# Where in the unit the second-norm rows and the keys are turned, in which PSUM bank, and when the router products come

## What was changed

In `body_steps`, `n2tr` leaves the third block of the unit and comes behind the transposes of the same unit. `kvtr` and `kvsplit` leave the third block and come behind the transposes of the unit before, the one at whose head their `rope` stands. `logits` stays in the unit after that of `n2tr` and comes at the end of the second block instead of in the third, behind output products instead of ahead of them. In the loop's regions both turns now write bank 6, which the context product also uses, instead of taking their turn in banks 3 to 5.

```diff
             if j == 1 and (t + 1 < NU or not last):
                 s.append(("qsplit", t + 1))
-            if j == 2:
-                if keys_at(1) is not None:
-                    s += [("kvtr", keys_at(1)), ("kvsplit", keys_at(1))]
-                if normed is not None:
-                    s.append(("n2tr", normed))
-                if routed is not None:
-                    s.append(("logits", routed))
             s += [("out", (t - 3, *heads[k])) for k in range(j * len(heads) // BLK, (j + 1) * len(heads) // BLK)]
+            if j == 1 and routed is not None:
+                s.append(("logits", routed))
             if j == 2 and has(t - 2):
                 s.append(("ctx", t - 2))
...
         for c in range(LB):
             if has(t - 1):
                 s.append(("tr", (t - 1, c)))
+        if normed is not None:
+            s.append(("n2tr", normed))
+        if keys_at(2) is not None:
+            s += [("kvtr", keys_at(2)), ("kvsplit", keys_at(2))]
     return s
...
             elif kind == "tr":
                 put((kind, *n), t_bank())
-            elif kind in ("kvtr", "ntr", "n2tr", "fb"):
+            elif kind in ("kvtr", "n2tr") and loop:
+                put((kind, n, 0), ACC)
+            elif kind in ("kvtr", "ntr", "fb"):
                 put((kind, n, 0), t_bank())
```

## The computation

```python
x = x + xattn(layernorm(x), ctx)     # 16 heads
x = x + moe(layernorm(x))            # 64 experts, top 8, room for 64 tokens each

# xattn, per batch
q_r = ((hidden_q @ Wq.T) -> heads) @ w_kc_q @ W_qr        # per head 112 x 64
kv_rope = kv_c * cos + rotate_half(kv_c) * sin            # 375 x 128
k_r = kv_rope @ W_kr.T                                    # per head 375 x 64
attn = softmax(q_r @ k_r.T)
ctx_c = attn @ kv_rope                                    # per head 112 x 128
out = (ctx_c @ w_kc_kv.T -> 16*128) @ Wo.T
# moe: logits = x @ router_w.T; softmax; top 8; per expert silu(x w1) * (x v1) @ w2, weighted and added
```

## Baseline

| what | value |
|---|---|
| median of 3 runs | 1864.15 us (1860.56 to 1864.39) |
| profiled execution | 1860.1 us, span 1858.3 us |
| TensorE busy | 1613.5 us, 87% of the span |
| VectorE, ScalarE, GpSimd busy | 52%, 41%, 40% |
| mean granted TensorE clock | 0.947 |

### Its profile

How to read it: one execution, slowest core, us unless ns; L and a number is a source line. 1 busy time by engine, 2 the same in 40 slices (tenths; PEclk the granted TensorE clock), 3 DMA queues, 4 the chain that set the end, 5 groups by cost and what they waited for, 6 DMA issues and landing times. The chain is left out here.

```text
span 1858.3 us, 27650 instructions
## 1 busy us (share of the span) xinstructions
PE 1613.5 (87%) x8677; PEld 1243.6 (67%) x8677; DVE 967.8 (52%) x2221; ACT 758.0 (41%) x1895; POOL 745.3 (40%) x588
## 2 busy tenths in 40 slices
PE   7999998999899989998899899988999867777776
PEld 5777777877777777777777777777777653333332
DVE  3556655556556556565556655655556543223232
ACT  2333335545545545455454545454545411111111
POOL 1000003645545455455554544545545402232232
PEclk9999999999999999999999999999999968888888
DMA  7545443114111111111111111111121037889985
GB/s 266 185 149 174 148 170 107 33 58 154 43 46 56 53 48 43 50 56 47 43 51 59 43 48 47 53 53 42 43 58 44 27 119 235 275 298 298 286 272 144
DMA packets 78703, 205.58 MB, mean 111 GB/s; under 512 B 8491, under 2 KB 34373, under 8 KB 71429
## 3 DMA queue, kind: packets, MB, share of 16 engines
q1 hardware_dynamic: 68702, 184.92, 30.5%
q0 software_dynamic: 7264, 18.09, 4.3%
q10 hardware_dynamic: 2630, 1.43, 0.3%
HBM read 150.52 MB, written 53.90 MB: 110 GB/s over the span
## 5 line engine op out<-in xcount | busy, mean ns | idle before, releaser
L707 POOL TENSOR_TENSOR prob<-prob,rinv 128x1500 f32<-128x1500 f32 x112 | 301.0, 2688 | 395.2 <-DVE rinv L917 395.1
L787 ACT ACTIVATE prob<-bank,negmax 128x375 f32<-128x375 f32 x448 | 256.3, 575 | 417.1 <-DVE negmax L912 417.1
L928 DVE TENSOR_TENSOR ctxTl<-bank,ctxTh 128x512 fp32r<-128x512 f32 (+1 forms) x128 | 78.2, 622 | 321.7 <-ACT ctxTh L799 321.7
L912 DVE TENSOR_REDUCE negmax<-bank 128x1 f32<-128x375 f32 x448 | 224.6, 539 | 16.4 <-PE bank L1284 9.1
L1284 PE MATMUL bank<-w_oh,ctxTh 128*112 128x512 f32 x512 | 215.9, 422 | 9.9 <-DVE x L947 9.8
L922 DVE TENSOR_TENSOR probTl<-bank,probTh 125x512 fp32r<-125x512 f32 x336 | 211.0, 684 | 17.4 <-ACT probTh L794 17.4
L712 POOL TENSOR_TENSOR qpTl<-qpf,qpTh 128x512 fp32r<-128x512 f32 x112 | 144.1, 1286 | 163.7 <-ACT qpTh L816 163.7
L1284 PE MATMUL bank<-w_ol,ctxTh 128*112 128x512 f32 x512 | 205.9, 402 | 0.0
L1284 PE MATMUL bank<-w_oh,ctxTl 128*112 128x512 f32 x512 | 205.7, 402 | 0.0
L794 ACT CAST probTh<-bank 125x512 fp32r<-125x512 f32 x336 | 173.9, 595 | 1.2 <-PE bank L1237 1.2
L1237 PEld LDWEIGHTS bank<-ident,prob 128*125 128x125 f32 x1344 | 163.7, 187 | 11.7
(11 more groups left out here) (144 smaller groups left out, 3004.1 us busy)
## 6 DMA issues: line engine op xcount, KB each, us to landing
w13s<-in_w SPq DMA_DIRECT2D x32, 1536.0 KB, 8.3
qp_rows<-qst SPq DMA_DIRECT2D x32, 896.0 KB, 4.2
qpf<-qp_rows SPq DMA_DIRECT2D x96, 256.0 KB, 2.7
w2s<-in_w SPq DMA_DIRECT2D x32, 768.0 KB, 10.6
f_q<-in_wquery SPq DMA_DIRECT2D x16, 544.0 KB, 3.9
n_rows<-n2w SPq DMA_DIRECT2D x32, 252.0 KB, 2.4
xs<-in_x SPq DMA_DIRECT2D x32, 224.0 KB, 4.3
x<-in_x SPq DMA_DIRECT2D x32, 224.0 KB, 2.6
```

Source lines behind the costliest of these rows:

```text
L707: nc.gpsimd.tensor_tensor(prob[n % 2][:, :, :], prob[n % 2][:, :, :], rinv[:, n % 2, :].rearrange("s (h l) -> s h l", l=1).broadcast_to([P ...
L787: nc.scalar.activation(prob[n % 2][:, j, :], banks[bank][:, 0:L], ACT.Exp, bias=negmax[:, n % 2, j:j + 1], accum_out=rsum[:, n % 2, j:j + ...
L912: nc.vector.tensor_reduce(negmax[:, n % 2, j:j + 1], banks[bank][:, 0:L], AX.X, ALU.max, negate=True).then_inc(max_done, 1)
L928: last = nc.vector.tensor_tensor(ctxTl[:, c:c + w], banks[bank][:, at:at + w], ctxTh[:, c:c + w].bitcast(F32), ALU.subtract)
```

## Forecast, written ahead of the run

The prediction took TensorE to set the loop's pace, with its wait for normalized rows the main loss. It summed 1864 - 88.8 (that wait) - 10 (small waits) + 5 (bunched steps) to about 1770 us, stated as 1772, range 1760 to 1796.

## Measured

New time over old: 0.935, so faster.

The changed kernel takes 1740.51 us (median of 4 runs, 1736.32 to 1745.72), the kernel before 1864.27 us beside it: a ratio of 0.935, 95% interval 0.9324 to 0.9377. The forecast was 1772 us, 1760 to 1796; the gain is 124 us where 92 us were forecast.

A forecast was written before the change was run, and what follows sets the result against it.

The forecast's parts named there:

- The wait goes as a whole: TensorE's in-loop wait for GpSimd's normalized rows vanishes once their transposes follow those of the probabilities: 88.8 us come off.
- the one of the last batch: The last batch's wait for normalized rows, probably the longest at 4.9 us, stays because nothing is left to fill it.
- The granted clock brings no loss: TensorE's granted clock, 0.98 at 90% busy and 1.00 in the fully busy unit, was expected to cause no loss.
- The small waits come back in half: Of 20 us of TensorE bank waits removed for keys and router product, about half return at score and context products.
- bunched steps: ScalarE and VectorE steps for keys and rows bunch at the unit's end, ahead of the next maxima: some 5 us return.
- side gain for the keys: Keys turned later no longer share the banks of the probabilities, a TensorE wait of 9.1 us.
- Slower by over 3 us in each batch through bunched copies: Shared bank and bunched copies hold the score chain over 3 us in each of 32 batches: about 1877 us; slower 0.03.

## Looking back

### Why the prediction was right in direction and too small

**The main cause.** TensorE sets the pace of the attention loop, and 32 times it stood still for about 2.9 us in the middle of a unit, since the normalized rows that it was to turn were still in work on GpSimd: 93.7 us, of which the change takes 88.8 away. Behind 17 of these waits its granted clock fell to 0.50 (1.2 GHz) for 3.41 us, and that cost another 23 to 29 us. With the turn of the rows moved alone, and nothing else of the change, the kernel took 1741.69 us, against 1740.51 with all of it and 1864.27 before.

**The wait goes as a whole: right.** The forecast reckoned that behind the transposes of the probabilities TensorE comes 4 us after the rows are ready. It comes 3.4 us after (836.16 against 832.74), in the loop no wait is left, and the one of the last batch stays with 4.9 us, as was said.

**The granted clock brings no loss: the step that failed.** The prediction read 0.98 over a long stretch and 1.00 in a fully busy unit, expected no loss, and put the term at zero; a gain it did not ask for. The same two numbers, read the other way, say that the loop with the waits was already losing speed: 2 to 3% of 1165 us is 23 to 35 us, most of the 31.5 us by which the forecast missed. In the profile it shows as busy time, not as idle time: from 342 us to the turn of the last batch's rows TensorE was busy 1038.5 us before and 1008.8 after, 29.7 us less with the same work. The cause is shown by a run of the kernel before in which TensorE made three extra products of 128 x 512 during each wait, so that it reached the rows hardly earlier (3.50 us after its last product before them, where it had been 3.56). Its clock was 1.00 and all other waits were unchanged. It took 1828.56 us against 1861.41, 33 us less, and in the trace 23.1 us of that lie in the loop.

With a clock term of 23 to 29 us the sum of the forecast is 1741 to 1747 us, where 1740.51 was measured. That it comes so close is in part luck: the small waits gave about 5 us less than was forecast, and 6.5 us of the gain in the trace lie among the experts, which the change does not touch and where no run shows a cause.

The Trainium skill describes this in "TensorE: Matmul & The Clock Gate", section "HAM oscillation — how this bites in real kernels": waits between groups of products let the clock fall to half, and each group that follows then starts cold, at a price of half the time spent throttled. By that rule the 17 stretches of 3.41 us cost 29 us, an estimate. The trace agrees with the price (29.7 us less busy time in the loop); with three extra products in each wait the stretches are gone and the loop is 23.1 us shorter. Here 17 of the 31 waits in the loop had such a stretch behind them, not each.

**The small waits come back in half: too hopeful, by about 5 us.** The forecast let 20 us of small waits for the banks of the probabilities and of the scores go, 10 come back, and 5 be lost to bunched steps. In fact the small waits of the loop sum to 31.5 us after and 31.7 us before, and keys and router product gain nothing: moved without the rows they gave 1863.74 us, ratio 1.0002. The keys are now turned into the bank that the context product needs next, and that product waits 26.6 us in the loop for VectorE to take the lower part of the keys out of it.

**The bank was spoken of only as a side gain for the keys: its weight was missed.** With all places of the change but the old banks the kernel took 1854.2 us. Right behind three transposes, all three banks of the probabilities are still being read; the keys then wait 86.1 us and the rows 32.4 us, and behind some of these waits the clock falls again. For the rows alone the bank is worth less: with their turn alone moved, the kernel took 1763.2 us where the turn kept its old banks, and 1741.69 where it used the bank of the context product.

**Slower by over 3 us in each batch through bunched copies: did not happen.** That was the forecast's sign of a slower kernel: the shared bank and the bunched copies would hold up the scores. The score products wait 3.4 us for exponentials in the whole loop.

### What to carry to other kernels

When the engine that sets the pace waits, price the wait twice: its length, and the stretch at half clock that can stand behind it, which hides in the busy time. A granted clock of 0.97 over the loop hid 23 to 29 us here. Put a step that consumes another engine's result behind work that does not depend on it, and give it a bank that is free at that moment: here the new places of rows, keys and router product without the new bank kept 7.5 of 124 us, and the rows alone, in their new place and an old bank, 98 us. A wait can be filled with throw-away products to learn what the clock alone is worth, but look for new stops: with ten products in each wait they hid nearly all of the gain, with three there were none.

### What was not expected of the hardware

**Not each wait costs clock.** In the kernel before, all 16 waits for the rows of 3.10 us or more in the loop were followed by a granted clock of 0.50, as the one at 842.67. Of the 15 of 2.56 us or less 14 were followed by 1.00, as the one at 809.68. With the turn of the rows moved alone and in an old bank, the loop has 31 waits of 38.1 us in all, none longer than 1.7, and the clock stays at 1.00. But the length alone does not decide it. With all places new and the old banks, two waits of 2.27 us for a bank end at 724.03 and 798.98, and this is what stands behind them:

```profile
724.00:727.40 3.40, 3.37 (x19) 3.05 (x20) 3.40 (x7) 1.85 (x6) 1.75 (x1) 1.00 0.01 4
799.00:802.40 3.40, 3.40 (x12) 3.20 (x13) 3.05 (x6) 1.54 (x5) 1.70 (x1) 0.53 0.00 1
```

What else decides it stays open. A shorter wait can give back more than the time that it is shorter by.

**With ten extra products in each wait TensorE stopped five times, 150 us apart.** The stops took 18.1 us in all, up to 4.1 us each, with no releaser in the profile; with three extra products, which the trace shows as six, none came. In the run with ten, one of the two DMA queues that carry instructions moves 36 packets from 600 to 1200 us. In the kernel before, the changed one and the one with three it moves none there; the other queue moves about 40 in each. This points to instructions being fetched again while the longer loop runs. That the stops are waits for them was not tested.

**A mask of 112 x 64 took VectorE 2264 ns in the median, and 195 ns at the least.** These are figures of the changed kernel. In the timeline of the kernel with all places new and the old banks it begins at 829.06 while GpSimd scales the probabilities (828.59 to 831.28), and ends at 831.32 with it. This keeps VectorE from the probabilities and so holds their banks; in the changed kernel it stands ahead of some of the takings of the keys. The Trainium skill says in "SBUF — State Buffer", section "Who interferes with whom", that some VectorE operations, `tensor_scalar` among them, can take the port pair that is shared with GpSimd, and that whoever comes second is then blocked until the first has finished. The trace agrees with it. Twice in the changed kernel, at the end, the mask is made while GpSimd does nothing, and it takes 0.20 us, the last time here:

```profile
1394.27 0.20 DVE L981 TENSOR_SCALAR mask<-rest 112x64 f32<-112x64 f32 x1
```

No run took the overlap away in the loop, so what it costs there is not known.
